# First part of a Nyström-attention sandwich kernel: load order, pooled sums on column groups, the place of the fills and of the second group's statistics

**Profile.** One profiled execution on the slowest core, in us unless ns is written; L12 is line 12 of the kernel. 1 busy time (PEld: TensorE's weight loads), 2 busy tenths in 40 slices (PEclk: granted clock), 3 DMA queues, 4 the chain that ended last, 5 costly groups with the idle time before them and its releaser, 6 DMA issues. The chain is left out here.

```text
span 1999.7 us, 50433 instructions
## 1 busy us (share of the span) xinstructions
PE 1623.2 (81%) x21132; PEld 1120.6 (56%) x21132; DVE 1460.2 (73%) x3164; ACT 983.9 (49%) x1599; POOL 253.8 (13%) x134
## 2 busy tenths in 40 slices
PE   2758868588576898898998999899898988888786
PEld 1547756477534556655654655564565565556554
DVE  8487793877865489579768957966876895796465
ACT  1147821488223554654554455465456546544442
POOL 4000000000200011111101211111120111111122
PEclk9969989699878899999999999999999999999888
DMA  5230001000122113131211213222122231311100
GB/s 165 75 106 3 4 23 53 2 3 3 44 61 68 34 43 76 42 85 50 60 57 50 75 31 85 56 62 63 46 72 56 53 77 42 85 40 45 33 32 32
DMA packets 125697, 104.60 MB, mean 52 GB/s; under 512 B 30368, under 2 KB 123424, under 8 KB 125472
## 3 DMA queue, kind: packets, MB, share of 16 engines
q1 hardware_dynamic: 124320, 99.29, 18.0%
q10 hardware_dynamic: 1152, 2.10, 0.3%
HBM read 56.23 MB, written 19.92 MB: 38 GB/s over the span
## 5 line engine op out<-in xcount | busy, mean ns | idle before, releaser
L760 ACT ACTIVATE p<-wide 128x1024 f32<-128x1024 f32 x128 | 124.0, 1021 | 118.6 <-PE wide L1461 117.9
L1521 PE MATMUL bank<-wrT,xrT 128*128 128x256 f32 x512 | 144.7, 445 | 46.1 <-ACT vv L726 36.2
L1042 DVE TENSOR_REDUCE m<-wide 128x16 f16<-128x1024 f32 x128 | 150.4, 1216 | 40.8 <-PE wide L1345 40.3
L737 ACT ACTIVATE e<-wide 128x1024 f32<-128x1024 f32 x128 | 124.4, 1021 | 83.6 <-PE wide L1378 72.3
L1521 PEld LDWEIGHTS bank<-wrT,xrT 128*128 128x128 f32 x512 | 113.0, 226 | 72.8 <-issue 40.0
L1034 DVE TENSOR_REDUCE m<-wide 128x2 f32<-128x1024 f32 x128 | 149.8, 1212 | 2.9 <-PE wide L1325 2.9
L610 POOL TENSOR_TENSOR ob<-ob,xm 128x1024 f32<-128x1024 f32 x32 | 77.0, 2405 | 472.9 <-DVE ob L273 472.9
L1501 PE MATMUL bank<-wo,oT 128*128 128x256 f32 x512 | 120.9, 390 | 6.2 <-DVE xT L1002 3.6
L1531 PE MATMUL acc<-xkT,wkT 128*128 128x512 f32 x256 | 120.0, 613 | 7.1 <-DVE xkT L1115 7.1
L1543 PE MATMUL bank<-wvT,ka 128*128 128x256 f32 x512 | 117.6, 383 | 1.3 <-ACT x2T L785 0.8
L594 POOL TENSOR_TENSOR xm<-yy,xres 128x1024 f32<-128x1024 f32 x32 | 76.1, 2379 | 325.9 <-issue 265.5
(11 more groups left out here) (283 smaller groups left out, 3866.8 us busy)
## 6 DMA issues: line engine op xcount, KB each, us to landing
x1in<-in_L_attn_x SPq DMA_DIRECT2D x8, 2048.0 KB, 14.0
xin<-in_L_attn_x SPq DMA_DIRECT2D x32, 512.0 KB, 4.3
k_stack<-kh SPq DMA_DIRECT2D x256, 64.0 KB, 2.0
xres<-in_L_attn_x SPq DMA_DIRECT2D x32, 512.0 KB, 4.1
out<-ob SPq DMA_DIRECT2D x32, 512.0 KB, 5.2
k_stack<-kl SPq DMA_DIRECT2D x128, 64.0 KB, 2.0
q_stack<-landmarks SPq DMA_DIRECT2D x192, 4.0 KB, 1.7
inverse<-X ACTq DMA_DIRECT2D x8, 256.0 KB, 2.2
```

The costliest lines, as they stand in the source:

```text
L737: sc.activation(e3[w][:, :], wide[w][:, :], ACT.Exp).then_inc(wide_drained[w], 1)
L760: sc.activation(p1[:, 2 * j:2 * j + 2, :], wide[w][:, :].rearrange("p (a n) -> p a n", a=2), ACT.Exp).then_inc(wide_drained[w], 1)
L1042: v.tensor_reduce(m1[:, tiles, 2 * w:2 * w + 2, :].rearrange("p t q x -> p q t x"), wide[w][:, :].rearrange("p (q t x m) -> p q t x m", q= ...
L1521: ins = mm(bank[j][:, t * A:(t + 1) * A], xrT[:, k, tok], wrT[:, k, :], start=(k == 0), stop=(k == KB - 1))
```

**Timings so far.**

| what | us |
|---|---|
| median of 3 executions | 2005.51 (2004.91 to 2010.79) |
| the profiled execution | 2001.4 |
| its span, first to last instruction | 1999.7 |
| part one, within the span | 0 to about 532 |
| PE busy in the span | 1623.2 (81%) |
| DVE busy in the span | 1460.2 (73%) |
| ACT busy in the span | 983.9 (49%) |

**Task.**

```python
k, q, v = (split_heads(x @ W) for W in (Wk, Wq, Wv)); q = q / 4         # 16 heads of 16
q_l = q.reshape(B, H, 64, 32, 16).sum(axis=-2) / 32                     # 64 landmarks: means over 32 tokens
k_l = k.reshape(B, H, 64, 32, 16).sum(axis=-2) / 32
s1 = softmax(q @ k_l.T); s2 = softmax(q_l @ k_l.T); s3 = softmax(q_l @ k.T)
z_star = moore_penrose_pinv(s2, 6)       # 6 times: xz = x@z; z = 0.25*z@(13I - xz@(15I - xz@(7I - xz)))
out = (s1 @ (z_star @ (s3 @ v))) @ Wo + bo
...
x = x + layernorm(attention(layernorm(x)))
x = x + layernorm(ffn(layernorm(x)))     # x is (8, 2048, 256), float32
```

**Patch.** All of it is in part one.

- **Loads.** SP issues the first row of x ahead of the weights; the other three rows of group one stay behind them. PE and ACT now wait for the seven matrices (`NW = 7`); the bias and the two mixing vectors have a semaphore of their own (`late_in`), for which DVE waits at the start of part two.
- **Fills.** POOL waits for the four constant casts of DVE (`eyes_made`, 4) before it fills the block-diagonal matrices.
- **Pooled sums.** A pooling matrix has 32 columns for 128 tokens in place of 64, and matmul t writes to the 32 output partitions of its group `t % 4`. The sums of four tokens' blocks then lie on partitions 32g to 32g+15, with zeros behind them; the landmarks are in another order, which the rest of the computation does not see. `stl`, `mvl`, `xl` and the transposes take all 128 partitions, and ACT drops the zeros when it copies the transposed landmarks (`xlT`). In group two the sums of row s wait until DVE has taken the last inverse of row s of group one out of the same bank.
- **Casts of the weights.** The low halves of the weights move on DVE from ahead of the first statistics to behind the last `pw` of group one.
- **Statistics.** A row's 16 `bn_stats` are cut into four steps of four. Of group two, the statistics of its first three rows lie in the inverse of group one, one step behind each phase from the first S phase on (15 steps), and its first two `pw` lie in the fifth iteration; the fourth row, its third `pw` and the fourth stay at the head of group two. ACT makes the roots of those three rows at the ends of iterations two to four.

The core of the diff:

```diff
-        NW = 7 + 1 + 2
+        NW = 7
...
-        pw = [sb(f"pw{i}", [P, NTL * (M + TM)], c=part1) for i in range(2)]
+        pw = [sb(f"pw{i}", [P, NTL * 32 + 4 * TM], c=part1) for i in range(2)]
...
+        def stat_steps(s):
+            return [("st", s, q) for q in range(NQ)] + [("mv", s)]
+
+        NQ = 4
+        AHEAD = [[k] for s in range(GR - 1) for k in stat_steps(s)] + [[], [("pw", 0)], [("pw", 1)]]
+        AHEAD += [[] for _ in range(4 * ITERS - len(AHEAD))]
+        STATS = [[k for name, s in STATS for k in (stat_steps(s) if name == "st" else [(name, s)])],
+                 stat_steps(GR - 1) + [("pw", GR - 2), ("pw", GR - 1)]]
...
         @block.sync
+            def load_rows(i, rows):
+                for s in rows:
+                    n = i * GR + s
+                    sp.wait_ge(p_pooled, i * GR + max(s + 1 - NX1, 0))
...
+            load_rows(0, [0])
             for w, (dst, src) in enumerate([(wq, Wq), (wk, Wk), (wv, Wv), (wo, Wo)]):
...
+                load_rows(i, range(0 if i else 1, GR))
...
         @block.gpsimd
+            pool.wait_ge(eyes_made, 4)
             for s in ROWS:
                 for t in (XT_bd, ST_bd, ZT_bd):
                     g.memset(t[s][:, :, :, :], 0.0).then_inc(p_zero, 1)
...
         @block.scalar
+                    if i == 0 and 1 <= it < GR:
+                        token_roots(1, it - 1)
...
         @block.vector
-            for w, src in enumerate((wq, wk, wv)):
-                dve.wait_ge(w16_hi, w + 1)
-                v.scalar_tensor_tensor(out=w16[:, w, 1, :, :], in0=src[:, :, :], scalar=WS, in1=w16[:, w, 0, :, :],
-                                       op0=ALU.mult, op1=ALU.subtract).then_inc(w16_lo, 1)
             for i in range(2):
                 v.memset(pw[i][:, :], 0.0).then_inc(eyes_made, 1)
...
+                for key in STATS[i]:
+                    statistics(i, *key)
+                if i == 0:
+                    for w, src in enumerate((wq, wk, wv)):
+                        dve.wait_ge(w16_hi, w + 1)
...
+                def ahead(it, phase):
+                    if i == 0:
+                        for key in AHEAD[4 * it + phase]:
+                            statistics(1, *key)
...
                     for s in ROWS:
                         low(("T2", it, s), ST_d[s], pm(pb[s][1]), -1.0 / SS)
+                    ahead(it, 1)
                     for s in ROWS:
                         low(("T3", it, s), ST_d[s], pm(pb[s][0]), 1.0 / SS)
                         blocks(("T3lo", it, s), ST_bd[s], ST_d[s])
+                    ahead(it, 2)
...
         @block.tensor
                     pe.wait_ge(p_dve, of(dve_steps, i, "pw", s))
+                    if i:
+                        pe.wait_ge(p_dve, of(dve_steps, i - 1, "ZTlo", ITERS - 1, s))
                     for t in range(NTL):
-                        ins = mm(pb[s][0][0:M, 0:A], pw[s % 2][:, t * M:(t + 1) * M], x1in[s % NX1][:, t, :],
-                                 start=(t == 0), stop=(t == NTL - 1))
+                        g = t % 4
+                        ins = mm(pb[s][0][32 * g:32 * g + 32, 0:A], pw[s % 2][:, t * 32:(t + 1) * 32], x1in[s % NX1][:, t, :],
+                                 start=(t < 4), stop=(t >= NTL - 4))
```

More of the change, by code:

```diff
@@ L159, in sandwich @@
                  + [("pw", GR - 2), ("pw", GR - 1)])
[L160 to L167, removed]
+        FRONT = [(n, s) for names in (["stl", "mvl", "xl"], ["lmlo", "qbd"], ["max", "shift"], ["sum", "rcp", "X", "rs"],
+                                      ["cs", "XTlo", "XTbd"], ["cm", "cg", "cr", "gb"], ["gcol", "gX", "gXT"],
+                                      ["Zlo", "ZTlo"])
+                 for s in ROWS for n in names]
@@ new lines, in sandwich @@
+        dve_steps, act_order = [], []
+        for i in range(B // GR):
+            dve_steps += [(i, *k) for k in STATS[i] + FRONT]
+            for it in range(ITERS):
+                for ph, names in enumerate(PHASES):
+                    dve_steps += [(i, n, it, s) for s in ROWS for n in names if not (n == "Zlo" and it == ITERS - 1)]
+                    if i == 0:
+                        dve_steps += [(1, *k) for k in AHEAD[4 * it + ph]]
+        pe_steps = [(i, *k) for i in range(B // GR) for k in pe_steps]
@@ new lines, in sandwich @@
+        roots = [("ln", GR - 1), ("rstd", GR - 1)]
+        for i in range(B // GR):
+            act_order += [(i, *k) for k in act_steps if len(k) == 2 and (k[0] not in ("ln", "rstd") or i == 0 or k in roots)]
+            for it in range(ITERS):
+                act_order += [(i, *k) for k in act_steps if len(k) == 3 and k[1] == it]
+                if i == 0 and 1 <= it < GR:
+                    act_order += [(1, "ln", it - 1), (1, "rstd", it - 1)]
+        act_steps = act_order
+        place = {id(steps): {k: n + 1 for n, k in enumerate(steps)} for steps in (pe_steps, act_steps, dve_steps)}
@@ L172, in of @@
         def of(steps, i, *key):
-            return i * len(steps) + steps.index(key) + 1
+            return place[id(steps)][(i, *key)]
         part2 = ctx.enter_context(ExitStack())
@@ L425, in _ @@
                         .then_inc(p_in[s], 16)
+            load_rows(0, [0])
+            for w, (dst, src) in enumerate([(wq, Wq), (wk, Wk), (wv, Wv), (wo, Wo)]):
+                sp.dma_start(dst[:, :, :], src.rearrange("(k p) n -> p k n", p=P)).then_inc(weights_in, 16)
+            for w, src in enumerate([W_r, W_k, W_v]):
+                sp.dma_start(wnat[:, w, :, :], src.rearrange("(k p) n -> p k n", p=P)).then_inc(weights_in, 16)
+            sp.dma_start(bo_all[:, :], bo.rearrange("(a n) -> a n", a=1).to_broadcast([P, A])).then_inc(late_in, 16)
+            for w, src in enumerate([mu_r, mu_k]):
+                sp.dma_start(mu[:, w, :], src.rearrange("(k p) -> p k", p=P),
+                             allow_slow_non_contiguous=True).then_inc(late_in, 16)
+            for i in range(B // GR):
+                load_rows(i, range(0 if i else 1, GR))
                 for s in ROWS:
@@ L876, in _, with done @@
                     ins.then_inc(p_dve, 1)
+            for i in range(B // GR):
+                def done(*k):
+                    dve.wait_ge(p_dve, of(dve_steps, i, *k))
+                for key in STATS[i]:
[3 more added lines that the diff above has]
+                        dve.wait_ge(w16_hi, w + 1)
+                        v.scalar_tensor_tensor(out=w16[:, w, 1, :, :], in0=src[:, :, :], scalar=WS, in1=w16[:, w, 0, :, :],
+                                               op0=ALU.mult, op1=ALU.subtract).then_inc(w16_lo, 1)
                 for s in ROWS:
                     dve.wait_ge(p_pooled, i * GR + s + 1)
-                    v.bn_stats(stl[s][:, :], pb[s][0][0:M, 0:A]).then_inc(p_dve, 1)
+                    v.bn_stats(stl[s][:, :], pb[s][0][:, 0:A]).then_inc(p_dve, 1)
                     done("stl", s)
@@ L965, in _ @@
                         blocks(("Slo", it, s), ST_bd[s], ST_d[s])
+                    ahead(it, 0)
                     for s in ROWS:
                         low(("T2", it, s), ST_d[s], pm(pb[s][1]), -1.0 / SS)
+                    ahead(it, 1)
                     for s in ROWS:
@@ L978, in _ @@
                                             ALU.mult).then_inc(p_dve, 1)
-            dve.wait_ge(p_act, len(act_steps) * B // GR)
-            dve.wait_ge(p_pe, len(pe_steps) * B // GR)
+                    ahead(it, 3)
+            dve.wait_ge(p_act, len(act_steps))
+            dve.wait_ge(p_pe, len(pe_steps))
             dve.wait_ge(lm_out, 16 * B)
```

86 lines of the change are left out of this document (41 added, 45 removed).

**Predicted.** Part one's heads were taken as bound by chains handed from engine to engine. First front 16.8 gained, inverse 8.2 lost, clock 1.4 lost per group, second front shorter: 36.8 in all, 2005.5 to 1968.7, range 1955 to 1985.

**Outcome.** New time over old: 0.973, so faster.

The changed kernel takes 1946.8 us (median of 4 executions, 1944.4 to 1952.6) against 2005.2 of the kernel before (4 executions). The ratio on record is 0.973, with a 95% interval of 0.9707 to 0.9753; the two medians alone give 0.971. The forecast was 1968.7 with a range of 1955 to 1985; the sign was right, the gain was larger than the range allowed. The profiled execution took 1952.6 (span 1950.8), 48.9 less in the span than before. Of that, 52.6 lie in part one (group two's last `X` starts at 479.04, before at 531.63); part two, whose stages the change leaves as they are, read 3.7 longer in this execution, the slowest of the four.

What follows compares the result with a forecast made beforehand.

Steps and rivals of the forecast that it cites:

- the one on `neg_sel`: Start of part one: DVE's `neg_sel` is held by POOL's fills to 24.96 and ends at about 25.3.
- The first rival: Start of part one: `neg_sel` not held, or by one fill only; first statistics at 9.2, time 1958.2; chance 0.15.
- The rest of the front's sum: Head of group one: first `pw` at 39.7, fourth row on DVE at 52.15, last landmarks at 66.6.
- first front, landmarks earlier by: Head of group one: last landmarks ready at 66.6 against 83.40, 16.8 gained.
- clock behind it, twice: Projections behind the pooling: PE may come cold, 1.4 lost for each group, bounds 0 and 2.8.
- inverse of group one: Moved statistics, 19.7 us of DVE work: 8.2 lost, from steps behind T2 and T3; those behind S and Z fit idle time.
- last product or `X` to landmarks of group two: Head of group two: landmarks ready 25.8 behind group one's last product in place of 56.8.
- sum: Part one: 36.8 gained in all at group two's landmarks, everything behind them moving up as it is.
- Start: Start of part one: casts 3.56 to 3.88, fills 3.95 to 24.96, first statistics at 26.65 in place of 29.45.
- Pooled sums: Pooling on PE: four column groups overlap, a row takes 2.0 at 2.4 GHz and 3.6 at 1.2 GHz.
- Second front: Head of group two: fourth row 8.45 and 1 more behind the pooling; landmarks at 297.4, 25.8 behind the last product.

Runs made afterwards that it cites:

- the five forms: One row's pooled sums alone, in five forms of weight width and column groups: narrower weights 7.12 and 7.09, turns on two groups halve a row, on four quarter it.
- the run with the fourth row early: Changed kernel with statistics steps only behind S and Z, plus group one's fourth row loaded at once and the third `pw` moved ahead: ratio 0.9718.

**Why the prediction was wrong.**

The failed step is the one on `neg_sel`: "I take it to be held to 24.96". It rested on likeness of kind, and kind does not matter. What mattered in the earlier trace rows was that the fills followed `eye`, an addition that reads, without a pause. Timeline of POOL before, the line ahead of the first fill, which starts at 3.46:

```profile
3.21 0.32 POOL L562 TENSOR_TENSOR eye<-ident 128x64 f32<-128x64 f32 x1
```

POOL's new wait does two things: it keeps the fills off the casts, and it puts a pause between `eye` and the fills. I saw only the first. The first rival (0.15) had `neg_sel` free, though not the reason, and with it the first statistics at 9.2 (measured 9.32) and the fourth row at 41.65 (40.40).

The rest of the front's sum was right: in the run without the wait, where a cast does hold DVE for 21.00, the first statistics start at 26.48 and the landmarks come at 66.02, where the prediction had 26.65 and 66.6. The difference between the two kernels, 11.7 at the landmarks, is the hold.

| step | predicted | measured |
|---|---|---|
| first front, landmarks earlier by | 16.8 | 29.1 |
| clock behind it, twice | -1.4 and -1.4 | -0.3 and -0.2 |
| inverse of group one | -8.2 | -7.4 |
| last product or `X` to landmarks of group two | 31.0 | 31.6 |
| sum | 36.8 | 52.8 |

- **Start.** Casts, fills and the fills of `pw` as foreseen; `neg_sel` and all behind it not. 12.3 of the 16 missed.
- **Pooled sums.** 1.93 hot and 3.64 cold for 2.0 and 3.6: right, and for the reason given (the five forms).
- **Clock.** Both fronts' projections ran at 1.06 for 8 matmuls, so the term was near zero. The reason given for it, that the work becomes too little to bring the clock up, failed: the third rows ran cold (3.64), but in the fourth (2.33 and 2.70) the clock rose. The upper bound of 2.8 for a group was too low: where PE did come cold, in the run with the fourth row early, it cost 10.8.
- **Inverse.** Right in size and in place: the steps behind T2 and T3 together cost (their shares were not told apart), those behind S and Z do not.
- **Second front.** 25.2 behind the last product for 25.8; the fourth row 9.1 behind the pooling's end for 9.45, and it is the wait that is late now.
- **From span to median.** The trace of part one gives 52.6; the medians differ by 58.4, and the ratio's interval reaches from 49.5 to 58.8. Of the 5.8 between trace and medians some 5 come from the kernel before: the first executions of it, which the forecast started from too (2005.5), have a higher median than those beside the later runs (1999.3 to 2000.7), and against the latter the change is worth about 53. Why they differ is not shown.
- **The first rival's time.** Its 1958.2 misses 1946.8 by 11.4: these 5 and some 5.5 in terms that it shared with the forecast (the rest of the first front 1.8, the clock 2.3, the inverse 0.8, the second front 0.6). So its 0.15 belongs to the mechanism more than to the number.

By the Trainium skill (SBUF — State Buffer, Who interferes with whom) the loser of the shared ports waits for the whole of the other's instruction. The traces here agree where POOL paused (1.7 to 1.9 for a fill of 1.75) and between adds (2.28); they disagree in one case where it paused, with two fills (3.50), and behind a lead that reads (10.4 for six fills, 21.0 for twelve). Why the hold outlives the reading operation is not shown by any run; only what ends it is.

**What to carry to other kernels.**

Before a row of fills on POOL, look at what POOL did just before: if it read something, one wait of POOL ahead of the fills, even for its own last result, keeps DVE's casts from waiting for all of them (here one wait for a fill, once for two, in place of twelve). Put work that is moved into a pipeline's loop only behind the phases whose successor already waits. When poolings or other short bursts feed a long chain on PE, keep PE busy between the burst and the chain (in group one two poolings in a row did it, in group two transposes without gaps), and read the duration of the chain's first matmuls after every edit.

**What was not expected of the hardware.**

- A reading operation of POOL, 0.24 to 0.37 us long, makes the fills behind it hold a cast of DVE for as long as they run without a pause: 10.4 us for six, 21.0 for twelve; without it one fill holds, 1.7 to 1.9, in one case two (3.50).
- The same projections ran at 1.06 or 1.91 us for 8, by the level at which they began: busy for all of 49.8 to 76, PE was granted 0.50 throughout (1.2 GHz), whereas in the kernel after the same work stayed at 1.00 (56 to 66; 2.4 GHz). By the Trainium skill (TensorE: Matmul & The Clock Gate, Part 1: The HAM clock gate) the level follows how busy PE has been; here a busy PE alone did not raise it.
